# Moving the BD decay, the logits copy and the gate matmuls within the steps of a Mamba-2 mixer with expert routing

**Profiler page.** How to read it: one execution, slowest core, us unless ns; L and a number is a source line. 1 busy time by engine, 2 the same in 40 slices (tenths; PEclk the granted TensorE clock), 3 DMA queues, 4 the chain that set the end, 5 groups by cost and what they waited for, 6 DMA issues and landing times. The chain is left out here.

```text
span 1227.4 us, 22206 instructions
## 1 busy us (share of the span) xinstructions
PE 1057.8 (86%) x7476; PEld 937.1 (76%) x7476; DVE 866.5 (71%) x2242; ACT 582.4 (47%) x1325; POOL 373.5 (30%) x322
## 2 busy tenths in 40 slices
PE   5899999999999999999999999999999663598740
PEld 4798888898989898989898989898988553475520
DVE  6886778777877777877777777777776658486520
ACT  5654545454545454545455454545544223285520
POOL 2404040404040404030303030303131214778863
PEclk9899999999999999999999999999999675598875
DMA  7100010100110101010102010202010201499875
GB/s 260 35 1 36 36 35 36 36 36 35 36 49 22 52 18 53 18 59 11 55 17 69 1 70 1 69 1 70 1 53 1 98 34 35 118 222 196 174 97 65
DMA packets 42906, 70.94 MB, mean 58 GB/s; under 512 B 7866, under 2 KB 14778, under 8 KB 42786
## 3 DMA queue, kind: packets, MB, share of 16 engines
q1 hardware_dynamic: 33490, 48.17, 11.6%
q0 software_dynamic: 9312, 21.44, 9.4%
HBM read 42.20 MB, written 28.44 MB: 58 GB/s over the span
## 5 line engine op out<-in xcount | busy, mean ns | idle before, releaser
L384 PE MATMUL bank<-uL,WH 128*128 128x256 f32 x1088 | 325.2, 299 | 6.6 <-ACT XC L696 5.0
L384 PE MATMUL bank<-uH,WL 128*128 128x256 f32 x1088 | 312.2, 287 | 0.0
L384 PE MATMUL bank<-uH,WH 128*128 128x256 f32 x1088 | 311.7, 287 | 0.0
L384 PEld LDWEIGHTS bank<-uL,WH 128*128 128x128 f32 x1088 | 210.4, 193 | 19.7 <-ACT XC L696 5.5
L384 PEld LDWEIGHTS bank<-uH,WL 128*128 128x128 f32 x1088 | 211.1, 194 | 1.4
L384 PEld LDWEIGHTS bank<-uH,WH 128*128 128x128 f32 x1088 | 211.0, 194 | 0.0
L991 DVE SCALAR_TENSOR_TENSOR XC<-RAW,CW,XC 128x256 f32<-128x256 f32 x384 | 171.4, 515 | 0.0
L344 POOL COPY S<-SN 128x512 f32<-128x512 f32 x16 | 12.9, 803 | 452.6 <-PE bank L542 452.6
L688 ACT COPY RAW<-bank 128x256 f32<-128x256 f32 x144 | 54.1, 376 | 146.9 <-PE bank L384 92.3
L353 POOL TENSOR_TENSOR XC<-XC 128x512 f32<-128x512 f32 x48 | 62.0, 1292 | 197.8 <-ACT XC L743 196.2
L565 PE MATMUL bank<-OL,GH 128*128 128x512 f32 x256 | 104.4, 408 | 0.8 <-ACT GH L739 0.8
(11 more groups left out here) (227 smaller groups left out, 2249.2 us busy)
## 6 DMA issues: line engine op xcount, KB each, us to landing
U<-u SPq DMA_DIRECT2D x16, 512.0 KB, 3.7
X<-u SPq DMA_DIRECT2D x16, 512.0 KB, 3.8
out<-X SPq DMA_DIRECT2D x16, 512.0 KB, 2.8
normed<-XN SPq DMA_DIRECT2D x16, 512.0 KB, 2.8
W<-w SPq DMA_DIRECT2D x12, 256.0 KB, 3.5
W<-w SPq DMA_DIRECT2D x24, 128.0 KB, 4.4
XC<-w_in SPq DMA_DIRECT2D x2, 512.0 KB, 5.8
XD<-w_in SPq DMA_DIRECT2D x2, 512.0 KB, 7.6
```

Source lines behind the costliest of these rows:

```text
L384: mm = nc.tensor.matmul(out, w[:, c, wcols], x[:, c, ucols], start=k == 0, stop=k == 3 * DC - 1)
```

**Old kernel.**

| what | value |
|---|---|
| time, median of 3 runs | 1231.23 us (1230.97 to 1233.42) |
| profiled execution, its own time | 1229.19 us |
| its span | 1227.4 us |
| TensorE matmuls busy | 1057.8 us, 86% of the span |
| VectorE busy | 866.5 us, 71% |
| ScalarE busy | 582.4 us, 47% |
| GpSimd busy | 373.5 us, 30% |
| granted TensorE clock, mean of the span | 0.919 |

**Reference program.**

```python
x = u
x = x + attn(layernorm(x), W_in, W_conv, b_conv, dt_bias, A_log, D, norm_w, W_out)
x = x + ffn(layernorm(x), gate_w, w1, w2, w3)

def attn(u, ...):
    zxbcdt = u @ W_in.T                       # z, x|B|C, dt
    dt = softplus(dt + dt_bias)
    x, B, C = silu(causal_conv4(xBC) + b_conv)
    Y = ssd(x * dt, -exp(A_log) * dt, B, C)   # per chunk: exp(segsum), B-decayed states, carried states
    g = (Y + x * D) * silu(z)
    return (g * rsqrt(mean(g * g) + eps) * norm_w) @ W_out.T

def ffn(x, ...):
    probs = softmax(x @ gate_w.T)             # the logits
    ...                                       # top 2, tokens gathered by expert, capacity 427
```

**Change tried.** On VectorE `b_decay` moves from behind the second norm to right behind `c_decay`, and `logit` moves from between the two `carry` calls to behind the convolutions of chunks 3 and 4. On TensorE `gates` moves from behind the last two segment sums (`seg(m, 2)`, `seg(m, 3)`) to ahead of them. The instructions themselves are the same.

```diff
@@ TensorE, step @@
                     gate_turn(n - 2)
                 if back:
                     states(m, 1)
+                if end and front:
+                    gates(n - 2)
+                if back:
                     seg(m, 2)
                     seg(m, 3)
-                if end and front:
-                    gates(n - 2)
                 pieces(6)
                 pieces(7, 8)
@@ VectorE, step @@
                 if back:
                     c_decay(m, c)
+                    b_decay(m, c)
                 if end and front:
                     norm2_stats(n - 2)
                     norm2_moments(n - 2)
...
                 if end and front:
                     norm2(n - 2)
                 if back:
-                    b_decay(m, c)
                     cb_mask(m)
                 convs(0)
...
                 if back and front:
                     carry(m, c, 0)
-                if end and front:
-                    logit(n - 2, b)
                 if back and front:
                     carry(m, c, 1)
...
                 convs(3, 4)
+                if end and front:
+                    logit(n - 2, b)
```

**Forecast.** The prediction took TensorE to set the pace in the token mixer, and summed about 13 us of shorter waits and 3 us of clock to about 16 us: 1215 us, 8 times in 10 between 1205 and 1226.

**Outcome.** Faster: a run takes 3.1% less time than it did.

The kernel after the change takes 1192.8 us (median of 4 runs, 1188.59 to 1194.46) against 1231.1 us before (1226.56 to 1233.42): a ratio of 0.9688, 95% interval 0.965 to 0.9726. The profiled execution took 1193.44 us, with a span of 1191.6 us and a mean granted clock of 0.923.

The account below looks back on a forecast made before the run.

Parts of the forecast that it names:

- The wait for BD goes away: Token mixer, TensorE before the first state products: with BD written ahead of the statistics, the 2.43 us wait goes away.
- BD's 1.29 us push XN back by as much, so TensorE waits 1.4 us for XN and only 0.9 to 1.0 us a step are gained: Second norm on VectorE: XN ends near 609.1 instead of 607.79 us; the gain is 0.9 to 1.0 us, not 2.4.
- The low clock counts in 2 or 3 steps, 3 us: TensorE from states to turning: 3.61 us at granted clock 0.67 instead of 2.54 us; counted in 2 or 3 steps.
- the typical turning of XN: TensorE's turning of XN after states and chunk 5: ran at full clock, so low clock counted in few steps.
- a way to a slower kernel: Token mixer: halved clock behind each 1.4 us XN wait costs 1.7 us against 0.9 gained; about 1242 us; slower: 0.05.
- Gates ahead of the segment sums cost under 0.3 us, and the logits copy frees VectorE where it isn't the limit: Last two segment sums: gates wait under 0.3 us for turned XN's copies; logits copy stops blocking VectorE, not the limit.
- idle time 13 us: TensorE in the mixer: 0.9 to 1.0 us gained a step, about 13 us over 14 steps.
- clock 3 us: TensorE from states to turning: low clock behind the BD wait avoided in 2 or 3 steps, 3 us more.

**Why the kernel got 38 us faster, and why 16 us were forecast.**

The main cause: TensorE, which sets the pace of the mixer, no longer waits for BD. Before, it waited 2.2 to 2.4 us in 13 steps and 1.3 us in one, 31.7 us in all; after, it never waits for BD, and what it loses to the wait for XN is about 4 us in all. With BD's write moved alone the kernel took 1187.8 us against 1234.23 us; with the gate matmuls and the logits copy moved alone it took 1229.64 us, which can't be told from no change.

1. *The wait for BD goes away.* Right. In the step that starts at 574.29 us VectorE has BD written 2.7 us before TensorE starts the states, and they start without a wait in every step.

2. *BD's 1.29 us push XN back by as much, so TensorE waits 1.4 us for XN and only 0.9 to 1.0 us a step are gained.* This step failed. XN started 13.46 us behind the start of the step instead of 13.38 us where two small VectorE operations had been long before, and 13.53 instead of 13.26 us where one had; TensorE lost 0.2 to 0.4 us a step to it. The gain was 2.0 us a step at full clock (57.2 against 59.2 us). The reason stood in the trace before: an operation on 128x16 numbers took 1.09 us, which others of its size did in 0.16 us, and ended as a GpSimd product ended. VectorE was held there, and BD's write filled the held time. Holding GpSimd's last four products back until later showed it: the two small operations then took 0.17 us in every step, and the same move of BD did push XN back, by 0.94 to 1.2 us. The Trainium skill, "SBUF — State Buffer", section "Who interferes with whom", says that VectorE and GpSimd share one pair of ports as an exclusive lock, and that a VectorE operation in a two-port mode or, beside a GpSimd operation that reads SBUF, one with two inputs in SBUF blocks until the GpSimd operation ends if that one came first; it names `tensor_scalar`, the form of both small operations, among those that can enter such a mode. The trace agrees: 1.09 us held, 0.17 us free. By the same section an operation with one input in SBUF and the other in PSUM, as BD's, doesn't contend; here it took 1.28 us ahead of the norm, beside the products, and 1.29 us behind them.

3. *The low clock counts in 2 or 3 steps, 3 us.* The mechanism was right, its size was off. It came in 8 of 14 steps and cost 1.5 to 1.6 us in each (60.8 against 59.2 or 59.3 us), some 12 us. The forecast had counted it by the typical turning of XN, which ran at full clock. The turning did so (1.04 us) in 9 of the 14 steps, but in 3 of these the clock had been low ahead of it, in the states and chunk 5; in the other 5 the turning itself took 1.3 to 1.8 us. The granted clock of whole steps, 0.97 against 1.00, would have counted all 8. With BD moved so far that the wait shrank from 2.3 or 2.4 us to 1.3 to 1.6 us, no step lost its clock, and the kernel took 1202.35 us: 12 us of idle time and 12 us of clock less. The forecast had named a way to a slower kernel, a low clock in every step behind a new wait of 1.4 us for XN. That wait didn't come, and waits of this length for BD lost no clock. The Trainium skill, "TensorE: Matmul & The Clock Gate", section "What's actually happening", says that the array's clock has two levels, 2.4 GHz and, after idle time, 1.2 GHz; the 0.50 granted from 60 to 70 us in the profiled execution after is the lower one, and the 0.67 of the stretch from the states to the turning, behind a wait for BD before, is a mix of both.

4. *Gates ahead of the segment sums cost under 0.3 us, and the logits copy frees VectorE where it isn't the limit.* Right: neither shows in the time.

The terms of the sum, forecast and measured over the 14 steps: idle time 13 us and 28 us, clock 3 us and 12 us.

What stays open is what decides whether a wait is followed by the low clock: of the steps that waited 2.30 us for BD in the kernel before, some lost their clock and some didn't, and with GpSimd's last four products held back in the kernel after, 10 of 14 steps lost it behind waits of no more than 0.33 us, near the gate matmuls. That the two moves around the gates cost something can't be ruled out within the few us by which executions of one kernel differ: the steps are equal to some 0.02 us, and the 5 us between the profiled executions with the full change and with BD's move alone arise before them, from the clock while the pipeline fills. That low clock isn't the mark of the moves around the gates: the kernel before with GpSimd's products held back had it too, 0.66 from 60 to 80 us.

**What to carry to other kernels.**

Before adding up what a moved operation delays, look for small operations on its way that are long for their size: they are held, and an operation put ahead of them may cost nothing. The sign is an end that coincides with the end of another engine's operation. Where TensorE sets the pace, price a repeated wait with the clock behind it, and count it by the granted clock of whole steps; shortening the wait to about 1.5 us gave that part back here, before the wait was gone. It is no safe length: other orders of work lost the clock behind shorter waits.

**What the runs showed of the hardware that was not expected.**

- Operations of 128x2 and 128x16 numbers on VectorE took up to 1.09 us beside GpSimd products of 1.04 us, and 0.17 us without them. The profile counts the held time as busy, not as a wait.
- The hold moves with the products: put beside the convolution of B and C, they stretched its three operations from 1.52 to 3.70 us.
- After waits of 2.2 to 2.4 us for BD TensorE's granted clock fell in 8 of 13 steps; after waits of 1.3 to 1.6 us with no other wait near, in none of 14 (one before, 13 with BD moved a small way).
- The longest wait doesn't decide it alone. With GpSimd's last four products held back in the kernel before, the clock fell in 7 of 14 steps, behind a second wait, 1.1 us for M, that came some 6 us after one of 1.3 to 1.5 us for BD. With the same hold in the kernel after, it fell in 10 of 14 steps just behind the gate matmuls, where no wait listed was over 0.33 us.
